# Pair products in the order of their sums, six heads' skips inside the first attention, and ring splits held until both tiles are normalised

## Chip, cores and metric

The kernel runs on the 8 cores of one Trainium2 chip. Each core takes 2 of the 16 sequences and works alone; no core sends anything to another. The metric is the device time of the slowest core, in microseconds. Engines: TensorE (PE in the profile, PEld for its weight loads), VectorE (DVE), ScalarE (ACT), GpSimd (POOL), SyncE (SP), which here only issues DMAs. All times below are in microseconds unless marked ns.

## The reference

A decoder of two layers on x, 16 sequences of 128 tokens with 256 channels, all float32. Each part adds its output to x, and all but one take the layer norm of x as input:

```
x = x + attn0(ln(x))                  # 16 heads of 128, 4 kv heads, rope, causal softmax
x = x + conv0(ln(x), ctx, ctx)        # gated long convolution, below
x = x + experts0(ln(x))               # 16 experts, top 6, and a shared one
x = x + attn1(ln(x))                  # Fourier transform of the heads, running sum over tokens
x = x + conv1(ctx, ctx, ln(x))        # the same kind of convolution
x = x + experts1(ln(x))               # 8 experts, top 2
```

The convolution splits the 256 channels into (head h, i) or (head h, j), 16 heads of 8 channels. For `conv0`, with v the normalised x and ctx as both other inputs:

```
kv[h,i,j,t] = v[h,i,t] * x2[h,j,t]                 # 64 pair products a head
y[h,i,j]    = causal convolution of kv[h,i,j] with the taps of head h, plus kv * skip
out[h,j,t]  = sum over i of y[h,i,j,t] * x1[h,i,t]
```

`conv1` has k = v = ctx, so its pair products do not depend on x and are symmetric in i and j; only the last product and sum take the normalised x. Its skip D of each head is added to the taps.

## The kernel before

A core holds its two tiles of 128 tokens in x, partition = token. The stages run one after another on five instruction queues that are written by hand; each stage is a function with one inner function for each engine, and semaphores join them. Float32 accuracy of the large matmuls comes from three passes (L108 to L110) on a high part, made by ScalarE (L120), and a low part, the difference (`sub_lo`, L124), made by DVE or GpSimd.

**Norms.** `norm_vector` (DVE) adds the last stage's sum to x (L184), takes statistics (L191 to L199), and normalises both tiles into xn (L203); between them `norm_gpsimd` makes the reciprocal root (L229) on GpSimd. `norm_turned` transposes xn on TensorE (L236).

**First attention.** `attention0` runs M = 8 units m (kv group and tile). In unit m DVE does row_max(m) (L872), probs_lo(m-1) (L124), recip(m) (L877), take_projected(m+2) (the rotation, L854 to L859) and output_lo(m-1) (L124 on oT_l). ScalarE does the exponentials (L714) after row_max and copies q and k (L702); GpSimd adds the rotated halves (L771) and normalises the probabilities (L779). After the loop come the last units' rests: output_lo(6), then `ahead.add_skip` for heads 0 to 5, then output_lo(7), which project_out(7) on TensorE waits for. TensorE's queue there is project_out(6), then project_out(7).

**Work ahead.** `Ahead` prepares the second convolution early: GpSimd makes the pair products of ctx into ahead_y (L415), DVE adds D times the identity to the taps (`add_skip`, L408, one instruction of 128x128 a head with both inputs in SBUF), TensorE convolves one head at a time (L349 to L351) in gaps between stages, and ScalarE copies the results back over the products (L450). The taps of this convolution are loaded from 25.8 on.

**First convolution.** `convolution0`: GpSimd makes the 64 pair products of a head for both tiles and both halves (L1008, 256 elements, three buffers), TensorE convolves them, DVE multiplies by ctxT (L1025) and sums over i (L1029) into oT. Beside the loop, the skip goes its own way: DVE makes w (L1019), TensorE sums it within heads (L973), ScalarE copies it to g (L997) after it has split the experts' constants, GpSimd multiplies it by ctx (L1011) and adds it to x (L1013). Only then (`skip_added`) may DVE's next norm add the convolution. SP's queue issues ring slot 2, the experts' constants (pick_raw last) and ring slot 3 once x has been added to after the attention.

**Ring splits.** The experts' weights pass through a ring (`WeightRing`). GpSimd splits the lower half of `in` for each slot (`split_lo_last`, L124 on in_l), and all of the low parts for the slots in ALONE. It does so right after `norm_gpsimd` at the start of the first convolution (slot 0, one instruction) and of both expert stages (slots 1 and 2, six instructions; slot 15, three).

**Experts.** The router (DVE from L1333 on; key at L1339) chooses experts. In the first layer its result goes into cell, which TensorE transposes (L1238) after three units of hidden sums; the fourth unit stands behind it in TensorE's queue.

**Second convolution.** `convolution1`: the products of the convolved pairs with the turned xn (L1599) are made by DVE for channel half 0 and by GpSimd for half 1. TensorE sums half 0 with identity matmuls (L1611), DVE reduces half 1 (L1637). DVE's queue: first_half(0), the second tile's xn, second_half(0), first_half(1), the first tile's add to x, second_half(1), statistics, the second tile's add.

Of the kernel before, what the change touches and what calls it, by code (L numbers as in the profile page):

```python
# [15 lines left out]
ALU = mybir.AluOpType  # L16
ACT = mybir.ActivationFunctionType
AX = mybir.AxisListType
# [3 lines left out]
B = BATCH // CORES  # L22
P = 128
S = 128
# [3 lines left out]
CB = DC * B  # L28
# [12 lines left out]
CH, CW = 16, 8  # L41
# [312 lines left out]
def per_channel(turned, h):  # L354

    return turned[:, :, h * CW:(h + 1) * CW]
# [5 lines left out]
def by_first(v):  # L362
    return v.unsqueeze(3).to_broadcast(PAIR_SHAPE)


def by_second(v):
    return v.unsqueeze(2).to_broadcast(PAIR_SHAPE)
# [6 lines left out]
class Ahead:  # L374
# [27 lines left out]

    def add_skip(self, dve, heads):

        dve.wait_ge(self.taps_loaded, 32)
        for h in heads:
            near = self.taps[:, h, 0:P]
            dve.scalar_tensor_tensor(out=near, in0=self.core.ident[:, :], scalar=self.dcol[:, h:h + 1], in1=near,  # L408
                                     op0=ALU.mult, op1=ALU.add).then_inc(self.skip_added, 1)
# [44 lines left out]
def attention0(core, ctx, ring, ahead):  # L454
# [3 lines left out]
    M = UNITS0  # L458
# [361 lines left out]
    def vector(dve):  # L820
# [9 lines left out]
        def split_q(g):  # L830
            dve.wait_ge(q_hi, g + 1)
            sub_lo(dve, w_l[:, g % 2, :, 0:GQ], w_raw[:, g % 2, :, 0:GQ], w_h[:, g % 2, :, 0:GQ]).then_inc(q_lo, 1)
# [28 lines left out]
        def take_projected(m):  # L861
            dve.wait_ge(proj_done, m + 1)
            if m == 1:
                dve.wait_ge(first_roped, 1)
            wait_from(dve, roped, m - 1)
            rotate(m, *keys(m))
            take_values(m)
            rotate(m, *queries(m)).then_inc(rope_mul, 1)
# [6 lines left out]
        def recip(m):  # L875
            dve.wait_ge(exp_done, m + 1)
            dve.reciprocal(rinv[:, m % 2, :], rsum[:, m % 2, :]).then_inc(recip_done, 1)  # L877
# [30 lines left out]
        for m in range(M - 1):  # L908
            row_max(m)
            if m >= 1:  # L910
                probs_lo(m - 1)
            else:
                split_out(0)
            if m in (1, 3):
                split_q(m // 2 + 2)
            recip(m)
            if m + 2 < M:
                take_projected(m + 2)
            if 1 <= m < M - 2:
                output_lo(m - 1)  # L920
        row_max(M - 1)
# [3 lines left out]
        probs_lo(M - 2)  # L925
        probs_lo(M - 1)
        output_lo(M - 2)
        ahead.add_skip(dve, range(0, EARLY_SKIPS))
        output_lo(M - 1)

        def before_last_unit():
# [9 lines left out]
def convolution0(core, early, ctx, ring, expert_consts):  # L941
# [5 lines left out]
    nT = core.sbuf(ctx, "c0_nT", [P, CB, S])  # L947
    oT = core.sbuf(ctx, "c0_oT", [P, CB, S])
    RING = 3
# [51 lines left out]

    def gpsimd(pool):
        core.norm_gpsimd(pool, 1)
        ring.split_lo_last(pool, 0)
        pool.wait_ge(nT_done, B)
        for h in range(CH):
            wait_from(pool, conv_done, h - RING + 1)
            pool.tensor_tensor(pairs[:, h % RING, :, :, :], by_first(per_channel(nT, h)), by_second(per_channel(ctxT, h)),  # L1008
                               ALU.mult).then_inc(prod_done, 1)
        pool.wait_ge(g_copied, 1)  # L1010
        pool.tensor_tensor(sk[:, :, :], g[:, :, :], ctok[:, :, :], ALU.mult).then_inc(sk_done, 1)  # L1011
        pool.wait_ge(sk_done, 1)
        pool.tensor_tensor(x[:, :, :], x[:, :, :], sk[:, :, :], ALU.add).then_inc(skip_added, 1)  # L1013
        expert_consts.split_lo(pool)

    def vector(dve):
        dve.wait_ge(early.aux_loaded, 48)
        dve.wait_ge(core.xn_done, 2 * B)
        dve.scalar_tensor_tensor(out=w[:, :, :], in0=core.xn[:, :, :], scalar=early.skip[:, 0:1], in1=ctok[:, :, :],  # L1019
                                 op0=ALU.mult, op1=ALU.mult).then_inc(w_done, 1)  # L1020
        for h in range(CH + 1):
            if h < CH:
                dve.wait_ge(conv_done, h + 1)
                wait_from(dve, o_done, h - RING + 1)
                dve.tensor_tensor(z[:, h % RING, :, :, :], as_pairs(ps_c[h % CR][:, 0:CB * PAIRS]),  # L1025
                                  by_first(per_channel(ctxT, h)), ALU.mult).then_inc(z_done, 1)
            if h >= 1:
                dve.wait_ge(z_done, h)
                dve.tensor_reduce(per_channel(oT, h - 1), z[:, (h - 1) % RING, :, :, :].rearrange("p a i j -> p a j i"), AX.X,  # L1029
                                  ALU.add).then_inc(o_done, 1)  # L1030
        dve.wait_ge(skip_added, 1)
        core.norm_vector(dve, 2, lambda b: ps_n[b][:, 0:D], lambda b: dve.wait_ge(back_done, b + 1))

# [83 lines left out]
def experts(core, ctx, ring, consts, sig, ahead, cfg):  # L1117
# [179 lines left out]

    def gpsimd(pool):
        core.norm_gpsimd(pool, phase)
        if cfg.biased:  # L1300
            ring.split_lo_gpsimd(pool, s0 + 1)
        ring.split_lo_gpsimd(pool, s0 + 2)
        for slot, c, R, n in units:
            if n != n_end:
                hidden_lo(pool, R, n).then_inc(sig.h_lo, 1)
            if c == 1 and slot < LAST_SPLIT:
                ring.split_lo_gpsimd(pool, slot + 3)
            if c == 1 and CH // 2 + slot < CH:

                ahead.pairs(pool, [CH // 2 + slot])  # L1310
# [274 lines left out]
def convolution1(core, ctx, ring, ahead):  # L1585
# [4 lines left out]
    tag = "c1_"  # L1590
    nT = core.sbuf(ctx, tag + "nT", [P, CB, S])
    oT = core.sbuf(ctx, tag + "oT", [P, CB, S])
    z = core.sbuf(ctx, tag + "z", [P, CB, CW, S])
    ps_n, ps_o = bank[0:2], bank[2:4]
    nt_done, nT_done, z_done, z_pool, o_done, back_done = core.sems(tag, "nt_done nT_done z_done z_pool o_done back_done")

    def times_xn(eng, a):
        shape = [P, CH, CW, CW]
        return eng.tensor_tensor(z[:, a, :, :].rearrange("p i (h j) -> p h i j", j=CW),  # L1599
                                 ahead.y[:, a, :, :].rearrange("p (h i) j -> p h i j", i=CW),  # L1600
                                 nT[:, a, :].rearrange("p (h i) -> p h i", i=CW).unsqueeze(3).to_broadcast(shape), ALU.mult)
# [20 lines left out]
    def gpsimd(pool):  # L1622
        core.norm_gpsimd(pool, phase)
        pool.wait_ge(ahead.kept, Ahead.HEAD0 + CH)
        for b in range(B):
            pool.wait_ge(nT_done, b + 1)
            times_xn(pool, B + b).then_inc(z_pool, 1)

    def first_half(dve, b):
        dve.wait_ge(ahead.kept, Ahead.HEAD0 + CH)  # L1630
# [3 lines left out]
    def vector(dve):  # L1634
        def second_half(b):
            dve.wait_ge(z_pool, b + 1)
            dve.tensor_reduce(oT[:, B + b, :], z[:, B + b, :, :].rearrange("p i s -> p s i"), AX.X, ALU.add).then_inc(o_done, 1)  # L1637

        second_half(0)
        first_half(dve, 1)  # L1640
        core.norm_vector(dve, phase + 1, lambda b: ps_o[b][:, 0:D], lambda b: dve.wait_ge(back_done, b + 1),
                         together=False, between=lambda: second_half(1))
# [4 lines left out]


EARLY_SKIPS = 6
END_ATTENTION0 = Place((0, 1), folds=range(0, 2))  # L1650
AT_CONV0 = Place((4, 5), folds=range(2, 3))
IN_CONV0 = (Place((4, 5), folds=range(3, 4)), Place((4, 5), folds=range(4, 5)),
# [203 lines left out]
```

## Time and profile before

| | us |
|---|---|
| median of 3 runs (240.9 to 243.52) | 242.62 |
| profiled execution | 241.91 |
| its span, slowest core (core 2) | 238.4 |
| spans of the 8 cores | 233.0 to 238.4 |
| TensorE busy / weight loads busy | 208.9 / 191.2 |
| DVE busy | 174.6 |
| GpSimd busy | 150.4 |
| ScalarE busy | 127.6 |
| mean granted clock of TensorE, cores | 0.977 to 1.000 |

The profile is of one execution, on its slowest core; the span goes from the first to the last instruction, and 3.5 of the execution lie around it. A row of the order of time gives the start, the duration, engine, line, operation, the tile written and the tiles read, the shape, and in brackets how long the engine had been idle before it and what ended that. Rows with x2 or more merge several instructions, and their duration is from the first start to the last end.

### The profile page before, as it was taken

What the parts mean: (1) busy time and instruction counts of PE and PEld (TensorE: products, weight loads), DVE (VectorE), ACT (ScalarE), POOL (GpSimd) and SP (SyncE); (2) the same over time, 40 slices, a digit from 0 to 9 for tenths busy, and PEclk for the clock granted to TensorE, in tenths of its full rate; (3) what the DMA queues carried; (4) which work ended last, traced back from release to release, by engine and by line L of the source; (5) the groups of instructions that cost most, each with busy time, mean ns of one, the idle gap of its engine ahead of it and who ended that gap; (6) DMA issues with size and microseconds to landing.
All of it is one profiled execution on the core that took longest, in us unless ns stands there. A gap on an engine that the chain in (4) does not pass through costs nothing.

```text
span 238.4 us, 4480 instructions; the slowest of 8 cores (233.0 to 238.4 us)
## 1 busy us (share of the span) xinstructions
PE 208.9 (88%) x1513; PEld 191.2 (80%) x1513; DVE 174.6 (73%) x370; ACT 127.6 (54%) x303; POOL 150.4 (63%) x161
## 2 busy tenths in 40 slices
PE   3398999998977998888899999999959768999994
PEld 2277889998966897788899999988547757999994
DVE  2275876766587599774999998996395996557854
ACT  2325877565761119546577567655722305757631
POOL 2039798676692786883887887773072727566851
PEclk9999999999997999999999999999997999999999
DMA  5993898915922680043346546634003000444001
GB/s 100 220 221 97 214 341 284 261 64 106 297 96 65 227 286 8 1 136 131 132 141 212 171 141 200 200 133 136 0 0 132 3 0 0 135 132 132 3 0 45
DMA packets 16325, 31.01 MB, mean 130 GB/s; under 512 B 2352, under 2 KB 9392, under 8 KB 15920
## 3 DMA queue, kind: packets, MB, share of 16 engines
q1 hardware_dynamic: 16304, 30.74, 43.1%
q8 instruction: 12, 0.20, 0.4%
q14 instruction: 9, 0.07, 0.1%
HBM read 30.48 MB, written 0.26 MB: 129 GB/s over the span
## 4 chain that ended last, share of the span: by engine, by line
PE 59%; DVE 21%; issue 5%; DMA 5%; ACT 4%; SPq 3%; POOL 1%; DVEq 0%; ACTq 0%; POOLq 0%
PE bank L108 15%; PE bank L110 14%; PE bank L109 14%; DMA a_wo_raw<-in_L_attn_Wo 5%; DVE c_oT L1029 4%; PE bank L605 3%; DVE xn L203 3%; DVE taps_sb L408 2%; PE bank L613 2%; DVE c_z L1599 1%; PE bank L1493 1%; PE bank L602 1%; DVE c_oT L1637 1%; PE bank L595 1%; PE bank L427 1%
## 5 line engine op out<-in xcount | busy, mean ns | idle before, releaser
L124 POOL TENSOR_TENSOR f_h_l<-f_h,f_h_h 128x256 fp32r<-128x256 f32 x39 | 32.2, 827 | 27.5 <-ACT f_h_h L120 27.5
L108 PE MATMUL bank<-f_xT_h,in_h 128*128 128x256 f32 (+1 forms) x164 | 46.1, 281 | 0.0
L110 PE MATMUL bank<-f_xT_h,in_l 128*128 128x256 f32 (+1 forms) x164 | 46.1, 281 | 0.0
L109 PE MATMUL bank<-f_xT_l,in_h 128*128 128x256 f32 (+1 forms) x164 | 45.9, 280 | 0.0
L124 POOL TENSOR_TENSOR in_l<-in_raw,in_h 128x512 fp32r<-128x512 f32 x26 | 34.7, 1335 | 0.2 <-ACT in_h L120 0.2
L108 PEld LDWEIGHTS bank<-f_xT_h,in_h 128*128 128x128 f32 (+1 forms) x164 | 30.9, 188 | 0.0
L110 PEld LDWEIGHTS bank<-f_xT_h,in_l 128*128 128x128 f32 (+1 forms) x164 | 30.7, 187 | 0.0
L109 PEld LDWEIGHTS bank<-f_xT_l,in_h 128*128 128x128 f32 (+1 forms) x164 | 30.7, 187 | 0.0
L120 ACT ACTIVATE in_h<-in_raw 128x1024 fp32r<-128x1024 f32 x21 | 22.2, 1056 | 12.5 <-PE bank L110 12.5
L108 PE MATMUL bank<-out_h,f_h_h 128*128 128x256 f32 (+1 forms) x82 | 23.7, 289 | 2.0 <-issue 1.4
L120 ACT ACTIVATE f_h_h<-f_h 128x256 fp32r<-128x256 f32 (+1 forms) x41 | 17.0, 414 | 12.7 <-DVE f_h L1377 9.1
L109 PE MATMUL bank<-out_l,f_h_h 128*128 128x256 f32 (+1 forms) x82 | 23.1, 282 | 0.0
L110 PE MATMUL bank<-out_h,f_h_l 128*128 128x256 f32 (+1 forms) x82 | 23.1, 281 | 0.0
L124 DVE TENSOR_TENSOR out_l<-out_raw,out_h 128x512 fp32r<-128x512 f32 x16 | 21.1, 1322 | 0.1
L229 POOL TENSOR_TENSOR rstd<-vare,minus_half 128x1 f32<-128x1 f32 x12 | 6.5, 550 | 21.7 <-DVE vare L199 21.7
L124 DVE TENSOR_TENSOR in_l<-in_raw,in_h 128x512 fp32r<-128x512 f32 x16 | 11.1, 691 | 9.6 <-ACT in_h L120 9.6
L108 PEld LDWEIGHTS bank<-out_h,f_h_h 128*128 128x128 f32 (+1 forms) x82 | 15.5, 189 | 3.0 <-issue 1.5
L108 PE MATMUL bank<-a_w_h,a_xT_h 128*128 128x512 f32 (+1 forms) x32 | 12.5, 391 | 3.7 <-ACT a_xT_h L120 3.7
L110 PEld LDWEIGHTS bank<-out_h,f_h_l 128*128 128x128 f32 (+1 forms) x82 | 15.5, 189 | 0.0
L109 PEld LDWEIGHTS bank<-out_l,f_h_h 128*128 128x128 f32 (+1 forms) x82 | 15.5, 189 | 0.0
L415 POOL TENSOR_TENSOR ahead_y<-ctxT_sb 128x256 f32<-128x256 f32 x16 | 13.2, 839 | 1.3 <-DMA ctxT_sb<-in_ctxT 1.3
L167 PE MATMUL bank<-ident_sb 128*128 128x128 f32 x64 | 9.8, 307 | 4.0 <-DMA ident_sb<-in_ident 4.0
(206 smaller groups left out, 623.5 us busy)
## 6 DMA issues: line engine op xcount, KB each, us to landing
in_raw<-in_L_in SPq DMA_DIRECT2D x21, 512.0 KB, 3.5
out_raw<-in_L_out SPq DMA_DIRECT2D x21, 256.0 KB, 4.0
taps_sb<-in_taps SPq DMA_DIRECT2D x2, 2048.0 KB, 13.0
a_w_raw<-in_L_attn_Wq SPq DMA_DIRECT2D x4, 512.0 KB, 7.6
a_wo_raw<-in_L_attn_Wo SPq DMA_DIRECT2D x4, 512.0 KB, 7.8
pick_raw<-in_pick SPq DMA_DIRECT2D x1, 1664.0 KB, 10.2
a_w_raw<-in_L_attn_Wk SPq DMA_DIRECT2D x4, 128.0 KB, 6.7
a_w_raw<-in_L_attn_Wv SPq DMA_DIRECT2D x4, 128.0 KB, 7.5
```

The source lines that it names most:

```text
L108: pe.matmul(out, lh, rh, start=start, stop=False, **more)
L109: pe.matmul(out, lh, rl, start=False, stop=False, **more)
L110: return pe.matmul(out, ll, rh, start=False, stop=stop, **more)
L120: return act.activation(dst, src, ACT.Copy)
L124: return eng.tensor_tensor(dst, src, hi.bitcast(F32), ALU.subtract)
L167: pe.matmul(bank[:, 0:P], self.ident[:, :], self.ident[:, :], start=True, stop=True)
L203: dve.tensor_scalar(self.xn[:, b, :], self.x[:, b, :], self.mv[:, b, 0:1], self.rstd[:, b:b + 1], ALU.subtract, ALU.mult).then_inc(self.xn ...
L229: pool.tensor_tensor(self.rstd[:, b:b + 1], self.vare[:, b:b + 1], self.minus_half[:, 0:1], ALU.pow).then_inc(self.rstd_done, 1)
L408: dve.scalar_tensor_tensor(out=near, in0=self.core.ident[:, :], scalar=self.dcol[:, h:h + 1], in1=near, op0=ALU.mult, op1=ALU.add).then_in ...
L415: pool.tensor_tensor(self.y[:, :, h * CW:(h + 1) * CW, :], by_first(of_head), by_second(of_head), ALU.mult).then_inc(self.pairs_made, 1)
L605: last = pe.matmul(s[:, h * S:(h + 1) * S], qkT[:, m % 2, h * HD:(h + 1) * HD], qkT[:, m % 2, GQ:GQ + HD], start=False, stop=h == REP - 1, ...
L1029: dve.tensor_reduce(per_channel(oT, h - 1), z[:, (h - 1) % RING, :, :, :].rearrange("p a i j -> p a j i"), AX.X, ALU.add).then_inc(o_done, 1)
```

## The change

1. **Pair order.** In the first convolution the pairs are laid out (j, i) and not (i, j): GpSimd's product repeats nT over the outer of the two and ctxT over the inner; DVE's product takes ctxT the other way round; the sum over i then runs over neighbours, where it took steps of 8 elements. In the second convolution GpSimd's product goes to a new buffer zs, laid out token-channel first and i last, so that DVE's sum over i runs over neighbours too; nT is repeated over a middle index where it was repeated over the innermost. The half that DVE multiplies stays as it was.
2. **Skips.** `add_skip` for heads 0 to 5 leaves its place between output_lo(6) and output_lo(7). Heads 0 and 1 come after take_projected in unit 4, heads 2 and 3 after it in unit 5, heads 4 and 5 before recip in unit 6. The wait for the taps stands inside the loop over heads.
3. **Held splits.** GpSimd waits until both tiles are normalised before its first ring split, in the first convolution and in both expert stages.

```diff
     def add_skip(self, dve, heads):
-        dve.wait_ge(self.taps_loaded, 32)
         for h in heads:
+            dve.wait_ge(self.taps_loaded, 32)
...
             if m in (1, 3):
                 split_q(m // 2 + 2)
+            if m == M - 2:
+                ahead.add_skip(dve, SKIPS_AT[m])
             recip(m)
             if m + 2 < M:
                 take_projected(m + 2)
+                ahead.add_skip(dve, SKIPS_AT.get(m, ()))
             if 1 <= m < M - 2:
                 output_lo(m - 1)
...
         output_lo(M - 2)
-        ahead.add_skip(dve, range(0, EARLY_SKIPS))
         output_lo(M - 1)
...
         core.norm_gpsimd(pool, 1)
+        pool.wait_ge(core.xn_done, 2 * B)
         ring.split_lo_last(pool, 0)
...
-            pool.tensor_tensor(pairs[:, h % RING, :, :, :], by_first(per_channel(nT, h)), by_second(per_channel(ctxT, h)),
+            pool.tensor_tensor(pairs[:, h % RING, :, :, :], by_second(per_channel(nT, h)), by_first(per_channel(ctxT, h)),
                                ALU.mult).then_inc(prod_done, 1)
...
-                                  by_first(per_channel(ctxT, h)), ALU.mult).then_inc(z_done, 1)
+                                  by_second(per_channel(ctxT, h)), ALU.mult).then_inc(z_done, 1)
...
-                dve.tensor_reduce(per_channel(oT, h - 1), z[:, (h - 1) % RING, :, :, :].rearrange("p a i j -> p a j i"), AX.X,
-                                  ALU.add).then_inc(o_done, 1)
+                dve.tensor_reduce(per_channel(oT, h - 1), z[:, (h - 1) % RING, :, :, :], AX.X, ALU.add).then_inc(o_done, 1)
...
         core.norm_gpsimd(pool, phase)
+        pool.wait_ge(core.xn_done, (phase + 1) * B)
         if cfg.biased:
             ring.split_lo_gpsimd(pool, s0 + 1)
         ring.split_lo_gpsimd(pool, s0 + 2)
...
-    z = core.sbuf(ctx, tag + "z", [P, CB, CW, S])
+    z = core.sbuf(ctx, tag + "z", [P, B, CW, S])
+    zs = core.sbuf(ctx, tag + "zs", [P, B, S, CW])
...
+    def times_xn_for_sum(eng, b):
+        shape, a = [P, CH, CW, CW], B + b
+        return eng.tensor_tensor(zs[:, b, :, :].rearrange("p (h j) i -> p h j i", j=CW),
+                                 ahead.y[:, a, :, :].rearrange("p (h j) i -> p h j i", j=CW),
+                                 nT[:, a, :].rearrange("p (h i) -> p h i", i=CW).unsqueeze(2).to_broadcast(shape), ALU.mult)
...
-            times_xn(pool, B + b).then_inc(z_pool, 1)
+            times_xn_for_sum(pool, b).then_inc(z_pool, 1)
...
-            dve.tensor_reduce(oT[:, B + b, :], z[:, B + b, :, :].rearrange("p i s -> p s i"), AX.X, ALU.add).then_inc(o_done, 1)
+            dve.tensor_reduce(oT[:, B + b, :], zs[:, b, :, :], AX.X, ALU.add).then_inc(o_done, 1)
...
 EARLY_SKIPS = 6
+SKIPS_AT = {4: (0, 1), 5: (2, 3), 6: (4, 5)}
```

## Rows read from the trace of the kernel before

**Rows 1.** The page: TensorE's busy time, and the chain's shares by engine.

```profile
PE 208.9 (88%) x1513; PEld 191.2 (80%) x1513; DVE 174.6 (73%) x370; ACT 127.6 (54%) x303; POOL 150.4 (63%) x161
PE 59%; DVE 21%; issue 5%; DMA 5%; ACT 4%; SPq 3%; POOL 1%; DVEq 0%; ACTq 0%; POOLq 0%
```

**Rows 2.** Order of time, 67 to 73: the end of the first attention.

```profile
67.80 4.34 DVE L408 SCALAR_TENSOR_TENSOR taps_sb<-ident_sb,dcol,taps_sb 128x128 f32<-128x128 f32 x6
69.00 0.60 ACT L120 ACTIVATE a_late_oT_h<-bank 128x512 fp32r<-128x512 f32 x1 [0.38 <-PE bank L110]
72.89 0.36 PE L108 MATMUL bank<-a_wo_h,a_late_oT_h 128*128 128x256 f32 x1 [2.50 <-DVE a_late_oT_l L124]
```

**Rows 3.** Order of time, 49 to 62: DVE's gaps in the attention, their neighbours.

```profile
49.72 1.55 POOL L771 TENSOR_TENSOR a_qk<-a_rc,a_rs 128x640 f32<-128x640 f32 x1 [0.75 <-DVE a_rs L855]
51.12 0.69 DVE L124 TENSOR_TENSOR a_oT_l<-bank,a_oT_h 128x512 fp32r<-128x512 f32 x1 [1.48 <-ACT a_oT_h L120]
...
54.65 0.60 ACT L702 ACTIVATE a_qkT<-bank 128x512 f32<-128x512 f32 x1 [0.67 <-PE bank L596]
...
61.07 0.18 DVE L877 RECIPROCAL a_rinv<-a_rsum 128x4 f32<-128x4 f32 x1 [1.42 <-ACT a_pr L714]
```

**Rows 4.** Order of time, 75 to 79: the norm before the first convolution.

```profile
75.49 0.40 DVE L203 TENSOR_SCALAR xn<-x,mv,rstd 128x256 f32<-128x256 f32 x1
76.77 1.26 POOL L124 TENSOR_TENSOR in_l<-in_raw,in_h 128x512 fp32r<-128x512 f32 x1
76.84 1.35 DVE L203 TENSOR_SCALAR xn<-x,mv,rstd 128x256 f32<-128x256 f32 x1 [0.67 <-POOL rstd L229]
78.29 0.75 DVE L1019 SCALAR_TENSOR_TENSOR c_w<-xn,skip,ctok 128x512 f32<-128x512 f32 x1
```

**Rows 5.** Order of time, the last norm before the second experts.

```profile
197.50 1.34 DVE L203 TENSOR_SCALAR xn<-x,mv,rstd 128x256 f32<-128x256 f32 x1 [0.66 <-POOL rstd L229]
```

**Rows 6.** Order of time, 98 to 108: the start of the first experts.

```profile
98.66 1.27 POOL L124 TENSOR_TENSOR in_l<-in_raw,in_h 128x512 fp32r<-128x512 f32 x1
100.13 0.44 PE L236 MATMUL bank<-ident_sb,xn 128*128 128x128 f32 x2 [0.86 <-DVE xn L203]
103.62 2.59 DVE L1339 SCALAR_TENSOR_TENSOR f_key<-f_ex,f_share,gate_b 128x16 f32<-128x16 f32 x2
107.85 0.44 PE L1238 MATMUL bank<-ident_sb,cell 128*128 128x128 f32 x2 [1.47 <-DVE cell L1349]
```

**Rows 7.** All skips by their line: ns min/median/max, first and last start.

```profile
L408 DVE SCALAR_TENSOR_TENSOR taps_sb<-ident_sb,dcol,taps_sb x16: 336/696/1383, 67.8 to 135.2; 128x128 f32<-128x128 f32 x16
```

**Rows 8.** By line, as rows 7: two reduces; then, in order of time, GpSimd's products.

```profile
L1029 DVE TENSOR_REDUCE c_oT<-c_z x16: 599/606/612, 82.1 to 94.6; 128x32 f32<-128x256 f32 x16
L872 DVE TENSOR_REDUCE a_nmax<-bank x8: 660/682/692, 22.4 to 61.2; 128x4 f32<-128x512 f32 x8
81.16 5.38 POOL L1008 TENSOR_TENSOR c_pairs<-c_nT,ctxT_sb 128x256 f32<-128x256 f32 x8 [0.18 <-PE bank L351]
```

**Rows 9.** Order of time, 78 to 96: the skip's way in the first convolution.

```profile
78.44 0.43 SPq L1089 DMA_DIRECT2D pick_raw<-in_pick  x1
88.68 0.34 ACT L120 ACTIVATE r_both<-r_raw 128x32 fp32r<-128x32 f32 x2 [8.71 <-DMA pick_raw<-in_pick]
94.10 1.27 POOL L1013 TENSOR_TENSOR x<-x,c_sk 128x512 f32<-128x512 f32 x1
95.86 0.75 DVE L184 TENSOR_TENSOR x<-x,bank 128x256 f32<-128x256 f32 x2 [0.60 <-PE bank L986]
```

**Rows 10.** Order of time: GpSimd on 1024 elements, and the second convolution.

```profile
65.31 2.39 POOL L124 TENSOR_TENSOR a_wo_l<-a_wo_raw,a_wo_h 128x1024 fp32r<-128x1024 f32 x1 [0.33 <-ACT a_wo_h L120]
189.50 1.98 POOL L1599 TENSOR_TENSOR c_z<-ahead_y,c_nT 128x1024 f32<-128x1024 f32 x1 [1.14 <-ACT c_nT L1618]
192.81 1.91 DVE L1637 TENSOR_REDUCE c_oT<-c_z 128x128 f32<-128x1024 f32 x1
```

**Rows 11.** Stretch 70 to 80: busy by engine, granted clock, DMA share, GB/s.

```profile
70.00:80.00 10.00, 7.44 (x34) 5.71 (x33) 7.67 (x17) 2.06 (x6) 4.62 (x7) 0.83 0.27 81
```

## The prediction, made before the changed kernel was run

> **What bounds the kernel now.** I read the page's busy shares and the chain of work that ended last first [rows 1]. TensorE is busy 88% of the span but only 59% of the chain; DVE (VectorE) holds 21% of it. So the expert layers are TensorE's, and the joints between the stages are DVE's, and a change at a joint is worth what it takes out of that chain. I then read the order of time at each joint that the diff touches.
>
> At the end of the first attention [rows 2] ScalarE has head group 7's output in oT_h at 69.60 (69.00 + 0.60). DVE is then in the six skips, 67.80 to 72.14, and only behind them makes oT_l. TensorE waits 2.50 for it. That is the largest hole.
>
> Inside the attention DVE has gaps: 1.48 before output_lo (two such, at the iterations m=4 and m=5) and 1.42 before recip(6) [rows 3].
>
> At three norms GpSimd starts a ring split of 1.26 just before the second tile is normalised, and that instruction takes 1.34 or 1.35 in place of 0.40 [rows 4, 5]. At the fourth joint, the start of the experts, DVE's two-input instructions sit behind GpSimd's splits [rows 6].
>
> **Skips moved.** Removed: six instructions of 4.34 in all. What this gives is not 4.34: output_lo(7) can start when ScalarE is done, at 69.65, and ends at about 70.3, when TensorE ends the work it has (72.89 − 2.50 = 70.4). So project_out(7) starts at 70.45 in place of 72.89: 2.4 less. The first tile's add must wait for TensorE's end at 70.4 and comes some 2.1 earlier, but the second tile sets the rest. Between 2.0 and 2.45; I take **−2.4**. SP's loads behind x_added move with it, its first issue among them.
>
> Added: two skips in each of three gaps. One costs 0.34 alone and 0.70 in the median, 1.38 at most [rows 7]; the long ones run beside GpSimd. At m=4 GpSimd's rotated sum (49.72, 1.55 long) starts in the same gap [rows 3]. The first skip goes ahead of it, the second waits until some 51.4 and ends at 51.6; output_lo(3), due at 51.12, starts 0.5 late. Behind it on DVE stand row_max(5), then the exponentials, then ScalarE's copy of q and k, which had itself stood idle 0.67 before 54.65 [rows 3]; 0.5 fits. m=5 is alike. At m=6 GpSimd is idle (its sum is over by 58.2), so two skips of 0.34 fit into 1.42. I cost this at nothing; the cover is that 0.67 of ScalarE and TensorE's own queue, and if the slack is gone up to 0.3 comes in. GpSimd's sum may slip 0.2 in each, inside the same slack.
>
> This is where a rule speaks against the change. The rows show one two-input DVE instruction waiting for a whole GpSimd one. The Trainium skill, SBUF — State Buffer, "Who interferes with whom", says that a DVE instruction with both inputs in SBUF and a GpSimd instruction that reads SBUF exclude one another, whoever started first keeping the ports to its end; by that every moved skip and the held splits can meet a new partner. The trace agrees, with 2.59 for two instructions on 16 elements [rows 6].
>
> **First convolution.** c_nT of the second tile comes earlier by part of the 0.95 that the norm gains (1.35 − 0.40) [rows 4]. But the held split (1.26) now starts when the tile is done, and meets DVE's c_w (0.75), also two-input: pairs start between 0.5 earlier and 0.2 later. I take 0.2 earlier. The split also gates SP's load of slot 3, at most 0.5 late, and nobody waits for that slot here.
>
> The loop: DVE reduces 256 elements in 0.606 (step of 8 elements), while a reduce of 512 with step 1 takes 0.682, from PSUM [rows 8]. With 0.07 to start, that is 1.2 ns an element for the latter and 2.1 for the former. Laid in order, 256 should take 0.38 (bounds 0.34 and 0.61). A head costs DVE 0.86 in step now (first reduce 82.1, last 94.6, ends crowded at the start); then it is 0.64, and TensorE's three matmuls become the pace: before DVE's queue fills, eight of GpSimd's products, each let go by TensorE, take 5.38, or 0.67 a head [rows 8]. Fifteen steps by 0.19 is 2.8. GpSimd's product keeps its cost: one operand is still repeated in the innermost place.
>
> Almost none of the 2.8 is paid out. x cannot be added to before GpSimd's skip sum, which ends at 94.10 + 1.27 = 95.37; DVE's add starts at 95.86 [rows 9]. That sum hangs on g, which ScalarE copies only after pick_raw has landed (88.68), a load that SP issued at 78.44 behind x_added. It moves by the 2.4 and by no more. So the loop and the norm together give 0.45 here.
>
> **Start of the experts.** All in times of before, the 2.4 left aside. The add comes at 95.4, and both tiles are normalised 1.3 earlier (0.45, and 0.9 from the held splits). TensorE turns the second tile at 100.13 now after a wait of 0.86 for it; counting its overlap with the first, it can do so 1.0 earlier and no more. So the gate's key instruction arrives at 102.6 in place of 103.62. But GpSimd's six splits, one after the other, now start at 98.8 instead of 98.66. Three two-input instructions of DVE (two keys and the product after them) must each find a boundary between two splits [rows 6]. At some 1.25 a split the boundaries lie at about 102.6, 103.8, 105.1 and 106.4. If the first key catches 102.6, the experts' cell comes 0.9 earlier; if it misses by a hair, 0.3 later than now. It is about even. With 0.4 and 0.6 for the two the sum of this joint, the 0.45 included, is **−0.2**, bounds −1.3 and +0.4. TensorE waits 1.47 for the cell now and will wait 1.5 to 2.5.
>
> **Second convolution.** Two reduces of 1024 take 1.9 each; by 1.2 ns an element they take 1.2, so −0.7 each. Against this, GpSimd's product loses its innermost repeat. With the repeat 1024 elements take 1.98, two full streams of 1024 take 2.39 (a_wo_l) [rows 10]. I take 2.39, between 1.98 and 2.4. The first product then ends 0.41 later, the second tile's norm, which waits for it, too; ScalarE and the second product follow. DVE's reduce ends 0.3 earlier and its own product then starts within 0.1 of GpSimd's, where the one that comes first keeps the other waiting. If DVE is first the joint gains 0.1 (with 1.98: 0.8); if GpSimd is first it loses 0.5. I take **+0.2**, bounds −0.8 and +0.5.
>
> **Second experts.** The last norm's 1.34 becomes 0.40; both transposes, the routing and the first hidden sums follow at once. The three splits slip 0.5 later, for slot 15, wanted four units on; the load behind them has several units too. DVE's gate work may wait for the last split, but ScalarE's table load covers it. **−0.9** (0.4 to 0.95).
>
> **Sum.** −2.4 − 0.2 + 0.2 − 0.9 = −3.3. The profiled execution took 241.91 (238.4 of span and 3.5 around it), so 238.6; the median shown is 242.62, so **239.3**.
>
> **Rivals.**
> *The moved skips hold up the attention (slower).* One mechanism: both skips of each gap wait a whole GpSimd instruction. At 1.38 each that is 2.76 in gaps of 1.48, 1.48 and 1.42, so 1.3 + 1.3 + 1.3 = 3.9 over. It decides once a gap's excess passes the 0.67 of slack. With all of it on the path: 242.6 − 3.3 + 3.9 = 243.2, and up to 246 if each late row_max also leaves TensorE waiting. Against it: GpSimd has one instruction in two of the gaps and none in the third [rows 3]. 0.07.
>
> *TensorE's clock falls at the start of the experts.* In 70 to 80 the granted clock was 0.83, a mean between its two levels, 2.4 and 1.2 GHz, and TensorE had waited 2.50 in it [rows 2, 11]. My second wait can grow to 2.5, and heavy matmuls follow. Some 3.5 at half speed costs 1.7, with a missed boundary: 241.2. For it: that one case; against it: the first wait goes away in turn. 0.20.
>
> *The order of the elements changes nothing.* The rows say that a reduce with a step costs 2.1 ns against 1.2, but from SBUF against from PSUM, so the memory and not the step could be the cause. Then the first convolution's 0.45 shrinks to nothing and GpSimd's 0.41 in the second is a pure loss: 242.6 − 3.3 + 0.2 + 0.5 = 240.0. The Trainium skill, VectorE: DVE Perf Modes, "Mode 1× (REGULAR) — the baseline", says that this mode takes odd strides as they come at one result a cycle, which would give this rival. SBUF — State Buffer, "Door 1", says that steps past 16 bytes cost more, which would not. 0.10.
>
> *The convolution's loop pays, and boundaries fall well.* If pick_raw lands earlier than the shift, or the key catches its boundary and DVE is first in the second convolution: 242.6 − 5 = 237.7. 0.13.
>
> **How the numbers follow.** The forecast's own case (238.3 to 240.4) has 0.50, the rivals 0.07, 0.20, 0.10 and 0.13. Two in ten are left out by 237.8 to 241.6. About 1% (2.4) is what a measurement tells from no change. Faster by more: nearly all of the forecast's (0.45), the good case (0.13) and half of the unchanged order (0.06), 0.64. Slower by more: the skips' upper part and some of two bad joints together, 0.05. Within: 0.31.
>
> **What would show it.** TensorE's wait before project_out(7) near 0.1, not 2.5. Skips at 0.34 to 1.4 in the gaps, with the row_max starts 6.3 apart as before. Reduces at 0.38 and 1.2. GpSimd's products in the second convolution at 2.39. The x add in the first convolution right behind GpSimd's sum. xn at 0.40 three times. Wrong if attention's last iterations stretch, if the reduces stay at 0.61, or if the cell transposes come before 104.5 or after 106 (before: 107.85).

## The result and the profile after

| | before | after |
|---|---|---|
| median of 4 runs each, same chip | 242.87 | 239.31 |
| ratio, 95% interval | | 0.9876 [0.983, 0.9923] |
| profiled execution | 241.91 | 238.94 |
| spans of the 8 cores | 233.0 to 238.4 | 229.2 to 236.4 |

The change makes the kernel 1.2% faster; 239.3 was predicted. Some executions fall into a slower state, in which the cores of one die show a lower granted clock: ratios here go by the fast executions alone, medians by all, and the traces of `order0_only` (column "order 0") and of `g_first` are of slow ones. In the same view as [rows 1], the page after:

```profile
PE 209.4 (89%) x1513; PEld 192.8 (82%) x1513; DVE 172.6 (73%) x370; ACT 128.1 (54%) x303; POOL 151.3 (64%) x161
PE 67%; DVE 13%; ACT 8%; DMA 7%; issue 2%; SPq 2%; DVEq 0%; ACTq 0%
```

Every engine's work is nearly what it was, but DVE's share of the chain fell from 21% to 13%. The gain is at the joints. The load of pick_raw, not among the lines that the page lists for the chain before, now holds 4% of it.

The cores start their attention at different times (their first score is 16 to 21 into the span, in every kernel), so absolute times of two traces can't be subtracted. I read eight distances on each core, from the first or last start of one line to that of another, and took the median over the cores. They carry the argument:

| distance between starts, median of 8 cores | before | skips | order 0 | holds | order 1 | after |
|---|---|---|---|---|---|---|
| attention's scores, first to last | 39.5 | 39.5 | 39.5 | 39.5 | 39.5 | 39.5 |
| last score to conv 0's first reduce | 21.35 | 18.8 | 21.6 | 21.85 | 21.35 | 18.8 |
| first to last reduce (loop of conv 0) | 12.5 | 12.5 | 9.7 | 12.5 | 12.5 | 9.7 |
| last reduce to GpSimd's skip sum into x | -1.05 | -1.1 | 1.7 | -0.8 | -1.2 | 1.8 |
| last score to the cell transposes | 47.1 | 44.5 | 46.9 | 47.4 | 47.3 | 44.0 |
| attention 1's last output to conv 1's last sum | 11.7 | 11.7 | 12.0 | 11.7 | 12.5 | 12.5 |
| conv 1's last sum to the second router | 6.6 | 6.6 | 6.6 | 5.7 | 6.0 | 5.1 |
| second router to the last expert's add to x (L1394) | 34.7 | 36.3 | 36.4 | 36.3 | 36.1 | 34.7 |

The middle columns are the first four experiments, on another chip, where the last stage took 36 in every kernel, with a granted clock of 0.88 to 0.95 in it against 1.00 here; they are judged by their own runs of before.

**End of the attention**, after, in order of time (compare [rows 2, 3]), core 0:

```profile
48.98 1.91 DVE L408 SCALAR_TENSOR_TENSOR taps_sb<-ident_sb,dcol,taps_sb 128x128 f32<-128x128 f32 x2
49.14 1.60 POOL L771 TENSOR_TENSOR a_qk<-a_rc,a_rs 128x640 f32<-128x640 f32 x1 [0.75 <-DVE a_rs L855]
50.80 0.68 DVE L124 TENSOR_TENSOR a_oT_l<-bank,a_oT_h 128x512 fp32r<-128x512 f32 x1
...
55.53 1.90 DVE L408 SCALAR_TENSOR_TENSOR taps_sb<-ident_sb,dcol,taps_sb 128x128 f32<-128x128 f32 x2
57.36 0.68 DVE L124 TENSOR_TENSOR a_oT_l<-bank,a_oT_h 128x512 fp32r<-128x512 f32 x1
...
59.15 0.60 DVE L408 SCALAR_TENSOR_TENSOR taps_sb<-ident_sb,dcol,taps_sb 128x128 f32<-128x128 f32 x2
60.48 0.18 DVE L877 RECIPROCAL a_rinv<-a_rsum 128x4 f32<-128x4 f32 x1 [0.73 <-ACT a_pr L714]
...
69.05 0.69 DVE L124 TENSOR_TENSOR a_late_oT_l<-bank,a_late_oT_h 128x512 fp32r<-128x512 f32 x1 [1.75 <-ACT a_late_oT_h L120]
69.89 0.36 PE L108 MATMUL bank<-a_wo_h,a_late_oT_h 128*128 128x256 f32 x1
```

Two pairs of skips meet a GpSimd instruction and take 1.9; the next DVE instruction follows without a gap. The third pair is alone and takes 0.60. TensorE's last work begins right behind DVE's low part: no bracket, where there was a wait of 2.50.

The wait took the clock along. The stretch 68 to 78 (busy by engine, the granted clock third from the end) of before on core 3, of before on core 1, and of after on core 3:

```profile
68.00:78.00 10.00, 7.28 (x37) 6.05 (x35) 7.61 (x18) 2.18 (x6) 4.64 (x6) 0.83 0.05 10
68.00:78.00 10.00, 6.09 (x38) 4.88 (x38) 8.75 (x19) 2.73 (x7) 5.60 (x7) 1.00 0.20 71
68.00:78.00 10.00, 8.76 (x54) 6.78 (x54) 6.24 (x14) 2.97 (x8) 7.30 (x9) 1.00 0.30 90
```

In the four kernels whose TensorE waits 2.50 here, the clock is below full behind the wait on 21 of 32 cores; in the six whose skips are moved, on none of 48. Before, the last score is 21.2 from the first reduce on the cores at full clock and 21.3 to 22.4 on the others.

**First convolution**, after, core 0, DVE's, ScalarE's and GpSimd's queues (compare [rows 4, 8, 9]):

```profile
73.72 0.41 DVE L203 TENSOR_SCALAR xn<-x,mv,rstd 128x256 f32<-128x256 f32 x1 [0.67 <-POOL rstd L229]
74.22 1.27 POOL L124 TENSOR_TENSOR in_l<-in_raw,in_h 128x512 fp32r<-128x512 f32 x1 [0.53 <-DVE xn L203]
74.24 1.79 DVE L1022 SCALAR_TENSOR_TENSOR c_w<-xn,skip,ctok 128x512 f32<-128x512 f32 x1
...
79.32 0.42 DVE L1028 TENSOR_TENSOR c_z<-bank,ctxT_sb 128x256 f32<-128x256 f32 x1
79.66 0.41 DVE L1032 TENSOR_REDUCE c_oT<-c_z 128x32 f32<-128x256 f32 x1
...
85.61 2.96 ACT L120 ACTIVATE picked<-pick_raw 128x3328 fp32r<-128x3328 f32 x1
88.48 0.58 ACT L999 ACTIVATE c_g<-bank 128x512 f32<-128x512 f32 x1
89.13 1.27 POOL L1014 TENSOR_TENSOR c_sk<-c_g,ctok 128x512 f32<-128x512 f32 x1 [2.44 <-ACT c_g L999]
90.48 1.27 POOL L1016 TENSOR_TENSOR x<-x,c_sk 128x512 f32<-128x512 f32 x1
91.78 0.75 DVE L184 TENSOR_TENSOR x<-x,bank 128x256 f32<-128x256 f32 x2 [2.67 <-POOL x L1016]
```

A head takes 0.67, the reduce 0.41 where it took 0.61. Then all of DVE stands still for 2.67: its add waits for GpSimd's sum, that for g, and g for a split of 2.96 that ScalarE does first. On every core of this trace the cell comes 42.1 to 42.3 behind the last score, plus the 0.4 to 3.2 by which GpSimd's sum starts behind the last reduce: that delay is paid in full. c_w and the held split start within 0.02 of each other, and c_w takes 1.79 in place of 0.75.

**Second convolution and the last norm**, after, core 1 (compare [rows 5, 10]):

```profile
176.76 1.22 DVE L1611 TENSOR_TENSOR c_z<-ahead_y,c_nT 128x1024 f32<-128x1024 f32 x1 [0.73 <-ACT c_nT L1630]
176.80 3.39 POOL L1605 TENSOR_TENSOR c_zs<-ahead_y,c_nT 128x1024 f32<-128x1024 f32 x1
180.25 1.21 DVE L1649 TENSOR_REDUCE c_oT<-c_zs 128x128 f32<-128x1024 f32 x1
181.33 2.36 POOL L1605 TENSOR_TENSOR c_zs<-ahead_y,c_nT 128x1024 f32<-128x1024 f32 x1 [1.14 <-ACT c_nT L1630]
181.38 3.38 DVE L1611 TENSOR_TENSOR c_z<-ahead_y,c_nT 128x1024 f32<-128x1024 f32 x1
184.82 2.05 PE L1623 MATMUL bank<-ident_sb,c_z 128*128 128x128 f32 x16 [2.09 <-DVE c_z L1611]
185.02 1.21 DVE L1649 TENSOR_REDUCE c_oT<-c_zs 128x128 f32<-128x1024 f32 x1
189.15 0.41 DVE L203 TENSOR_SCALAR xn<-x,mv,rstd 128x256 f32<-128x256 f32 x1 [0.66 <-POOL rstd L229]
```

GpSimd's second product comes 0.05 before DVE's (on all eight cores), and DVE's, 1.22 alone, takes 3.38. The last norm's instruction is back at 0.41.

### The profile page after: what moved, and what is told of

The parts are those of the page before. It is cut to its first block, busy times and chain, and to the rows that moved or that the text cites. A ratio compares the mean times of both kernels' runs of the same rounds, so it can differ in the third digit from the quotient of the medians.

```text
span 235.6 us, 4481 instructions; the slowest of 8 cores (229.2 to 236.4 us)
## 1 busy us (share of the span) xinstructions
PE 209.4 (89%) x1513; PEld 192.8 (82%) x1513; DVE 172.6 (73%) x370; ACT 128.1 (54%) x303; POOL 151.3 (64%) x161
## 4 chain that ended last, share of the span: by engine, by line
PE 67%; DVE 13%; ACT 8%; DMA 7%; issue 2%; SPq 2%; DVEq 0%; ACTq 0%
PE bank L108 16%; PE bank L110 15%; PE bank L109 15%; DMA pick_raw<-in_pick 4%; PE bank L605 3%; DMA a_w_raw<-in_L_attn_Wq 3%; DVE c_z L1611 2%; PE bank L613 2%; PE bank L167 2%; PE bank L1623 1%; PE bank L595 1%; PE bank L1496 1%; ACT in_h L120 1%; PE bank L349 1%; PE bank L602 1%
## 5 line engine op out<-in xcount | busy, mean ns | idle before, releaser
L108 PE MATMUL bank<-f_xT_h,in_h 128*128 128x256 f32 (+1 forms) x164 | 46.7, 285 | 0.0
L110 PE MATMUL bank<-f_xT_h,in_l 128*128 128x256 f32 (+1 forms) x164 | 46.7, 285 | 0.0
L109 PE MATMUL bank<-f_xT_l,in_h 128*128 128x256 f32 (+1 forms) x164 | 46.4, 283 | 0.0
L124 POOL TENSOR_TENSOR in_l<-in_raw,in_h 128x512 fp32r<-128x512 f32 x26 | 34.7, 1336 | 1.8 <-DVE xn L203 1.6
L108 PEld LDWEIGHTS bank<-f_xT_h,in_h 128*128 128x128 f32 (+1 forms) x164 | 31.5, 192 | 0.0
L109 PEld LDWEIGHTS bank<-f_xT_l,in_h 128*128 128x128 f32 (+1 forms) x164 | 31.4, 192 | 0.0
L110 PEld LDWEIGHTS bank<-f_xT_h,in_l 128*128 128x128 f32 (+1 forms) x164 | 31.3, 191 | 0.0
L108 PEld LDWEIGHTS bank<-out_h,f_h_h 128*128 128x128 f32 (+1 forms) x82 | 15.5, 189 | 2.5 <-ACT f_h_h L120 1.2
```

Of the source, the lines that this page charges most:

```text
L108: pe.matmul(out, lh, rh, start=start, stop=False, **more)
L109: pe.matmul(out, lh, rl, start=False, stop=False, **more)
L110: return pe.matmul(out, ll, rh, start=False, stop=stop, **more)
L124: return eng.tensor_tensor(dst, src, hi.bitcast(F32), ALU.subtract)
```

## The experiments

Four kernels each do one part alone (the pair order split into its two convolutions), and are timed in one call against the kernel before (243.78 on that chip). My theory was the prediction's: the skips give most, the held splits 0.9 at the last norm, the two orders next to nothing, since what they save meets other waits. The rival was that the order pays by itself.

**The skips alone.** Its distances are the table's column "skips".

```diff
+            if m == M - 2:
+                ahead.add_skip(dve, SKIPS_AT[m])
...
+                ahead.add_skip(dve, SKIPS_AT.get(m, ()))
...
-        ahead.add_skip(dve, range(0, EARLY_SKIPS))
```

> The kernel before with part 2 alone: the six skips in three gaps of the attention. My theory: TensorE's wait before the last unit's output product goes from 2.50 to about 0.1, the span is 2.4 shorter (240.2 to 240.7 by the median shown, ratio 0.990), and the attention's score products, 39.5 from the first to the last on every core before, keep their 39.5. Theory 'the moved skips hold up the attention': the 39.5 grows by 0.5 to 4 and the ratio is 0.995 to 1.005.

240.7 against 243.78, ratio 0.9892 [0.9833, 0.9951]. The scores keep their 39.5: the skips are hidden whole. The way from the last score to the first convolution's reduces is 2.55 shorter in the median, on every core 18.8 (before 21.2 to 22.4), and so is that to the cell. Of this 2.4 is the wait itself (21.2 to 18.8 on cores at full clock); the rest, up to 1.2 on a core, is the clock that no longer falls behind it. The ratio makes this part 2.6 of the time, as the distances do; the medians make it 3.1.

**The first convolution's order alone:** `by_first` and `by_second` exchanged in `convolution0`, and this.

```diff
-                dve.tensor_reduce(per_channel(oT, h - 1), z[:, (h - 1) % RING, :, :, :].rearrange("p a i j -> p a j i"), AX.X,
-                                  ALU.add).then_inc(o_done, 1)
+                dve.tensor_reduce(per_channel(oT, h - 1), z[:, (h - 1) % RING, :, :, :], AX.X, ALU.add).then_inc(o_done, 1)
```

> The kernel before with the pair order of the first convolution alone. My theory: each reduce takes 0.41 in place of 0.61, the sixteen heads 9.7 in place of 12.5 between their first and last reduce, but the add to x still comes right behind GpSimd's skip sum (L1013), which hangs on the load of pick_raw: 0.5 or less off, ratio 0.998. Theory 'the loop is the bound': 2.8 comes off, ratio 0.989. Theory 'the order changes nothing': reduces stay at 0.61.

244.2, ratio 1.0015 [0.9966, 1.0064]: no gain. The reduce falls from 606 to 409 ns and the loop by 2.8, yet the cell comes 0.2 earlier in the median. The cores say why: where GpSimd's skip sum starts 1.1, 0.6 or -0.2 from the last reduce, last score to cell is 45.3, 44.8 and 44.2; where it starts 1.6 to 2.9 behind, it is 46.6 to 48.6. That wait swallows the loop's gain. It does so in part through the clock: on four of those five cores the clock was 0.79 to 0.89 between the last reduce and the cell. And behind the cell this trace loses more than it had gained: the second attention takes 14.9 in the median, on no core under 14.5, where it took 13.9.

**The held splits alone.**

```diff
         core.norm_gpsimd(pool, 1)
+        pool.wait_ge(core.xn_done, 2 * B)
...
         core.norm_gpsimd(pool, phase)
+        pool.wait_ge(core.xn_done, (phase + 1) * B)
```

> The kernel before with the held ring splits alone. My theory: the second tile's normalisation takes 0.40 in place of 1.34 three times. It pays 0.9 at the second experts; at the first experts the gate's cell still waits for the GpSimd splits, so the distance from the skip sum to the cell transposes stays within 0.5 of before; at the first convolution the held split meets DVE's w product and 0.2 or less comes off. Together 0.9 to 1.3, ratio 0.995. Theory 'each hold pays its 0.95': 2.8 off, ratio 0.988.

242.45, ratio 0.995 [0.9903, 0.9997]. At the last norm 0.9 is gained (6.6 to 5.7, on all cores 5.6 or 5.7). In the first layer it gains 0.9 up to the router too (from the last reduce 7.6 before, 6.6 or 6.7 here, on seven of eight cores in both) and gives back 0.5 from router to cell (5.6 to 6.15), where DVE's gate work waits for GpSimd's later splits. Ahead of the first convolution nothing is gained: on the cores at full clock the last score is 21.2 from the first reduce in both kernels, and the medians (21.85 against 21.35) differ by which cores' clock fell.

**The second convolution's order alone:** `times_xn_for_sum`, zs, and this.

```diff
-            dve.tensor_reduce(oT[:, B + b, :], z[:, B + b, :, :].rearrange("p i s -> p s i"), AX.X, ALU.add).then_inc(o_done, 1)
+            dve.tensor_reduce(oT[:, B + b, :], zs[:, b, :, :], AX.X, ALU.add).then_inc(o_done, 1)
```

> The kernel before with the pair order of the second convolution alone. My theory: GpSimd's product grows from 1.98 to 2.36, DVE's two reduces fall from 1.91 to 1.21, and DVE's second product, started just behind GpSimd's second, waits it out (3.4 in place of 2.25), so that from the last output product of the attention to the last identity sums it is 0.5 to 0.9 longer, of which the shorter last reduce gives 0.5 to 0.7 back: between 0.3 faster and 0.5 slower, ratio 0.999 to 1.002. Theory 'the reduces' gain is paid': 1.4 off, ratio 0.994.

244.21, ratio 1.0036 [0.9991, 1.0081]. The reduce is 1206 ns in place of 1933, but from the attention's last output to the second router it is 18.5 against 18.3 on the cores at full clock (on three cores, whose TensorE clock was below full, 20.6). The by-form view of GpSimd's and DVE's groups in this kernel:

```profile
L1602 POOL TENSOR_TENSOR c_zs<-ahead_y,c_nT 128x1024 f32<-128x1024 f32 x2 | 5.7, 2870 | 1.7 <-ACT c_nT L1627 1.7
L1646 DVE TENSOR_REDUCE c_oT<-c_zs 128x128 f32<-128x1024 f32 x2 | 2.4, 1206 | 0.0
```

Before, the mean of GpSimd's two products was 2492 ns: each is 0.38 longer, and with it DVE's product that waits for one.

The next four kernels are the changed one plus one edit each, timed together with the changed one itself (before: 243.21). They ask where the rest of the gain went. The changed kernel again:

> The changed kernel once more, beside the next three, as their base. Ratio to the kernel before 0.983 to 0.992; the sixteen heads 9.7 between first and last reduce, and TensorE at half clock around the second convolution on two to four of the cores.

239.24, ratio 0.9819 [0.9729, 0.9908], with the distances as in the first profile (44.2 to the cell, 103.8 to the second attention).

**The skip's g copied first**, ahead of the split of the constants, to let the sum be ready:

```diff
-        expert_consts.split_hi(act)
         act.wait_ge(g_done, 1)
         act.activation(g[:, :, :], ps_g[:, :].rearrange("p (b d) -> p b d", b=B), ACT.Copy).then_inc(g_copied, 1)
+        expert_consts.split_hi(act)
```

> The changed kernel, with ScalarE copying g before it splits the experts' constants, so that GpSimd's skip sum no longer waits for the load of pick_raw. If that sum is what swallows the 2.8 of the faster loop, as I have it, the sum comes right behind GpSimd's last product, DVE's add to x follows TensorE's transposes, and the add comes 1.0 to 3.0 earlier; from the attention's last score product to the cell transposes 43.9 becomes 42.5 to 43. Total 1.0 to 1.5 off against the changed kernel. Theory 'the skip sum was not the bound': the add to x stays where it is against the attention's end.

238.18, ratio 0.9789 [0.9712, 0.9866]. GpSimd's and DVE's queues, core 1:

```profile
83.53 1.28 POOL L1014 TENSOR_TENSOR c_sk<-c_g,ctok 128x512 f32<-128x512 f32 x1
84.89 1.27 POOL L1016 TENSOR_TENSOR x<-x,c_sk 128x512 f32<-128x512 f32 x1
...
86.73 0.75 DVE L184 TENSOR_TENSOR x<-x,bank 128x256 f32<-128x256 f32 x2 [0.75 <-PE bank L988]
```

GpSimd no longer waits, DVE waits 0.75 for TensorE and not 2.67 for GpSimd. Last score to cell is 42.1 in the median and 42.0 to 42.6 on all eight cores (after: 42.6 to 45.5). So what the chain pick_raw, split, g, sum took from the first convolution's order is shown: 1.9 of 2.8. Against the changed kernel beside it the time fell by 1.1 in the medians and 0.7 by the ratios; the intervals overlap.

**The splits of the second slot behind the cell:**

```diff
         if cfg.biased:
             ring.split_lo_gpsimd(pool, s0 + 1)
+            pool.wait_ge(sig.cell_done, 1)
         ring.split_lo_gpsimd(pool, s0 + 2)
```

> The changed kernel, with GpSimd's three splits of ring slot 2 in the first experts held until DVE has written the cell. If it is the splits that hold up DVE's two-input instructions, the two keys take 0.2 to 0.5 in place of 1.9 to 2.2, the cell is written 2 earlier, TensorE's wait before the cell transposes falls from about 2 to under 0.5, and the net is 1.0 off, since slot 2 is then ready some 1.0 late for TensorE. Theory 'it is the routing's own length': the keys' duration and the cell transposes stay.

239.58, ratio 0.9761 [0.9617, 0.9905]. Beside it stand 239.24 and 0.9819: the medians are the same, the ratios, of two and three executions, differ by 1.4 of the time, and the intervals overlap widely. Its worth is read from the distances alone. The gate's key instructions in the changed kernel, core 0, and TensorE's cell transposes on cores 0 and 1:

```profile
100.72 1.92 DVE L1342 SCALAR_TENSOR_TENSOR f_key<-f_ex,f_share,gate_b 128x16 f32<-128x16 f32 x2
101.31 1.29 POOL L124 TENSOR_TENSOR in_l<-in_raw,in_h 128x512 fp32r<-128x512 f32 x1
104.28 0.44 PE L1240 MATMUL bank<-ident_sb,cell 128*128 128x128 f32 x2 [0.80 <-DVE cell L1352]
...
100.51 0.44 PE L1240 MATMUL bank<-ident_sb,cell 128*128 128x128 f32 x2 [2.21 <-DVE cell L1352]
```

and in this one, core 3:

```profile
95.44 1.28 POOL L124 TENSOR_TENSOR in_l<-in_raw,in_h 128x512 fp32r<-128x512 f32 x1
98.54 0.38 DVE L1343 SCALAR_TENSOR_TENSOR f_key<-f_ex,f_share,gate_b 128x16 f32<-128x16 f32 x2
100.58 1.29 POOL L124 TENSOR_TENSOR in_l<-in_raw,in_h 128x512 fp32r<-128x512 f32 x1 [3.87 <-DVE cell L1353]
```

The two keys take 0.38 and not 1.92, and router to cell is 4.0 to 4.2 on all cores (after: 5.0 or 6.4). But last score to cell falls by 1.0 only (44.0 to 43.0): on six cores the router now comes 8.6 or more behind the skip sum, and on the two with 7.3 the whole is 40.8 and 41.6. What those six lost is shown under the next experiment.

**TensorE kept busy.** The kernel multiplies the identity with itself in some gaps to keep the clock up; their product is not read. This adds such matmuls: 7 before the last transposes of the second attention, 17 in place of 11 between the two tiles' transposes in the second convolution, and 8 between its two sums.

```diff
+                core.keep_clock(pe, bank[0], 7)
...
-                core.keep_clock(pe, bank[6], 11)
+                core.keep_clock(pe, bank[6], 17)
...
+            if b == 0:
+                core.keep_clock(pe, bank[6], 8)
```

> The changed kernel, with 7 identity matmuls more before the second attention's last transposes, 6 more between the two transposes of the second convolution and 8 more between its two sums, all in TensorE's idle time. If the longer waits of that stretch are what lets the granted clock fall on the slowest cores, no core shows under 0.9 between 170 and 194, the second sums take 2.05 everywhere (3.1 to 3.7 on three cores now), and the slowest core gains 1.0 to 1.5. If the clock falls for another reason, the same cores show 0.5 to 0.75 there and the time is unchanged or up to 0.5 longer by the matmuls.

237.01, ratio 0.9722 [0.9609, 0.9836]. The stretch 170 to 194 of core 0, busy by engine and granted clock, first of the changed kernel, then of this one:

```profile
170.00:182.00 12.00, 9.13 (x37) 7.29 (x38) 8.88 (x28) 2.57 (x8) 5.19 (x6) 0.72 0.19 66
182.00:194.00 12.00, 8.15 (x63) 7.72 (x63) 10.14 (x9) 2.64 (x6) 6.64 (x4) 0.93 0.00 1
```

```profile
170.00:182.00 12.00, 11.01 (x83) 9.48 (x82) 10.09 (x20) 2.58 (x7) 7.41 (x6) 1.00 0.19 67
182.00:194.00 12.00, 11.47 (x96) 10.64 (x95) 9.64 (x26) 4.59 (x11) 6.95 (x6) 1.00 0.01 1
```

In the changed kernel six of eight cores have a clock under 1.00 in 170 to 182 (0.72 or 0.86: part of the time at 1.2 GHz in place of 2.4), here none. The same sums of the second convolution, core 0, of the changed kernel (one of the 16 is missing in its trace), then of this one:

```profile
191.44 2.86 PE L1623 MATMUL bank<-ident_sb,c_z 128*128 128x128 f32 x15 [2.10 <-DVE c_z L1611]
```

```profile
185.69 2.05 PE L1624 MATMUL bank<-ident_sb,c_z 128*128 128x128 f32 x16 [0.33 <-DVE c_z L1612]
```

The second attention takes 13.9 from its first product (L1478 of before) to its last output (L1493) on all eight cores (changed: 13.9 to 15.5) and from there to the second router 17.6 or 17.7 (17.6 to 19.7). On core 0, the slowest of the changed kernel's run, 35.1 became 31.5. By the medians 2.2 is gained, by the ratios 2.4; the intervals overlap, the distances show the place.

The clock also explains the six cores above. The changed kernel's router comes 7.3 behind the skip sum on four cores, whose clock in 90 to 96 was 1.00, and 8.8 on four, where it was 0.72 to 0.83. Cores 0 and 1 of its first profile:

```profile
90.00:96.00 6.00, 3.60 (x19) 3.63 (x20) 2.65 (x11) 3.30 (x8) 4.67 (x8) 0.74 0.01 1
```

```profile
90.00:96.00 6.00, 5.81 (x51) 5.59 (x50) 2.63 (x9) 3.50 (x12) 5.47 (x6) 1.00 0.01 4
```

Where the router is late by 1.5, the cell follows 5.0 behind it and not 6.4: both ways 13.7 or 13.8 in all. The end of GpSimd's splits sets the cell, and hides the slow clock. Take the splits away and the clock shows: in that kernel the six cores with the late router have 0.67 to 0.73 in 90 to 96, and the two others, which came to the cell after 40.8 and 41.6, have 1.00. From the skip sum to the cell that edit takes 13.7 to 11.4 or 11.5 where the clock stays up, so it gives some 2.3 there; where it falls it gives 1.0 or less (13.8 to between 12.6 and 13.8).

## Why the prediction was right, and where it was not

**Skips, -2.4: right.** On cores at full clock it is 2.4 (21.2 to 18.8), and TensorE's wait fell from 2.50 to 0.1. The median's 2.55 and the 22.4 of some cores of before have a cause that the forecast left out of this term: with the wait, the fall of the clock behind it went too. The prediction names it only as an argument against its clock rival ("the first wait goes away in turn"), and there it was right. The hiding was costed at nothing and cost nothing; the skips took 1.9 beside GpSimd, as foreseen, and the attention kept its 39.5. The rival in which they hold it up is out.

**First convolution's loop, -2.8, of it 0.45 paid: right in kind.** The loop fell by 2.8 exactly, the reduce to 0.41 (0.38 foreseen), and GpSimd's sum took the gain. The skip sum went from 1.05 ahead of the last reduce to 1.8 behind.

**The held split and c_w, -0.2: missed.** They meet, c_w takes 1.79, and the first reduce comes no earlier than with the skips alone (18.8 both). The bounds held.

**Loop and start of the experts together, -0.2 with bounds -1.3 and +0.4: measured -0.5** (44.5 with the skips alone, 44.0 with all). The boundary picture held better than its odds: from the start of GpSimd's sum on, the cell is set by when GpSimd's splits let the gate through. TensorE's wait for it was 0.8 on the cores with a late router and 2.2 on the others, against 1.5 to 2.5 foreseen. Last score to cell fell by 3.1, which puts the transposes at 107.85 - 3.1 = 104.7 in the times of before: inside the 104.5 to 106 given.

**Second convolution, +0.2: right.** GpSimd's product took 2.36 (2.39), the reduces 1.21 (1.2). Of the two orders that I left open, the bad one came on all eight cores: GpSimd first. The last sum starts 0.8 later (11.7 to 12.5), and the way from it to the router is 0.6 shorter with the shorter reduce: at full clock the part costs 0.2 (18.3 to 18.5). The term leaves out the clock: with this order alone three cores whose clock fell took 20.6, where the two such cores of before took 18.7 and 18.9.

**Second experts, -0.9: right.** 6.6 to 5.7 alone. With the second convolution's order, which alone makes it 6.0, it is 5.1: the two add up.

**Sum.** -2.55, -0.5, +0.2 and -0.9 make -3.75; the medians differ by 3.56, the forecast said 3.3. In the profiles the way from the last score to the last add is only 2.8 shorter in the median core (174.7 to 171.9), since the second attention came out 0.8 longer with its clock (13.9 to 14.7). The time is that of the slowest core over several executions, and no single trace adds up to it.

**The clock rival, 0.20: the event came, there and elsewhere.** It was expected behind a longer wait for the cell. Four cores have a wait of 2.2 there, and three of them lose 0.5 to 1.5 from the cell to the second attention (1.7 foreseen), with a clock of 0.72 to 0.91 in 102 to 108; the fourth loses nothing. Larger losses are ahead of the router, where they are hidden, and around the second attention and convolution, up to 3.6 on a core. The prediction had put nothing on those. It is not new there: on two of eight cores of the trace of before the second attention takes over 14.0, and a clock of 0.86 goes with it. But it seems more frequent with the first convolution's order. Without that order it is over 14.0 on 2, 4, 1 and 3 of 8 cores (before, skips, holds, order 1), with it on 8 (order 0) and on 6 in each of the other four traces, `clock_kept` left aside. That is one trace of each kernel, and why an earlier stage should do this is open. So the time that the order seems to lose again may lie here as well as in the wait for GpSimd's sum.

**The order changes nothing: fell.** 606 to 408 ns and 1933 to 1206 ns with the same sources in the same memory: it is the step. So the rule that I cited from the Trainium skill, VectorE: DVE Perf Modes, "Mode 1× (REGULAR) — the baseline", is not borne out here, and that of the Trainium skill, SBUF — State Buffer, "Door 1", is. Yet the rival's price was near the truth for another reason: alone, neither order changed the time. On the rule that DVE and GpSimd exclude one another (the Trainium skill, SBUF — State Buffer, "Who interferes with whom") the traces agree wherever the two meet: DVE's instructions take 3.38 for 1.22, 1.79 for 0.75, and 1.92 for 0.38.

**What stays open.** Not tried: the three helpful edits in one kernel (g first, the second slot's splits behind the cell, the kept clock); the same with the second convolution's order undone; and GpSimd's second product held until DVE's is done, which should give DVE 1.22 in place of 3.38. By distances the first two edits should add to more than 1.9, but no run shows it.

## What to carry to other kernels

Work that stands between a producer and a waiting engine costs whatever that engine waits, not what it takes: 4.34 of skips cost 2.5, and were free in earlier gaps, although two of the three pairs took 1.9 there and not 0.6. A wait of TensorE can cost its clock besides: look at the granted clock behind it. Before speeding up a loop, follow everything else that must be there at its end: here a copy behind a split of 2.96 on a third engine took 1.9 of 2.8. And look at which of two starts comes first where DVE and GpSimd both read SBUF: DVE's product of 1.22, started 0.05 behind GpSimd's of 2.36, took 3.38, so the order of the starts was worth more than the 0.73 that the new layout saved.

## What was not expected of the hardware

GpSimd's product of 1024 elements costs 2.36 with the repeat over a middle index and 1.98 with it over the innermost: the layout that helps DVE's sum by 0.73 costs GpSimd 0.38.

DVE's sum over eight elements at a step of 8 (256 elements) or of 128 (1024 elements), from SBUF, costs 1.5 to 1.6 times that over neighbours (606 to 408 ns, 1933 to 1206).

TensorE's granted clock falls on some cores and not on others in the same stretch of one execution (0.72, 0.86 and 1.00 in 170 to 182 of the changed kernel). Filling TensorE's gaps with matmuls that nobody reads removed this on all eight cores of the one trace taken. At the end of the first attention it was the other way round: there a wait of 2.50 went away, and with it the fall, 21 of 32 cores against none of 48.
